# Reordering the work of five interleaved stages, and giving one of them a tile of its own

**Profile.** The page is one execution under the profiler, slowest core; times in us unless marked ns, Lnnn a source line. Parts: engine busy times, 40 slices in busy tenths (PEclk is TensorE's granted clock), DMA queues, the critical chain, the costliest instruction groups (busy, mean ns, idle before and its releaser), DMA issues. The chain is left out here.

```text
span 3209.5 us, 60029 instructions
## 1 busy us (share of the span) xinstructions
PE 2694.1 (84%) x22080; PEld 1832.8 (57%) x22080; DVE 2408.0 (75%) x5922; ACT 1487.2 (46%) x2593; POOL 1198.0 (37%) x1761
## 2 busy tenths in 40 slices
PE   0788988888898888889888889888889898889875
PEld 0455555665665556656566656556666556656553
DVE  5577778787777877777777777787777777777754
ACT  0334554444555444455534455544445544455543
POOL 2344333334433343443333443334343333443321
PEclk9999999999999999899989899999889888899987
DMA  3111110111111011111011111101111101111100
GB/s 112 46 44 45 46 36 20 40 44 46 47 45 35 19 44 44 46 46 43 25 29 44 46 46 43 32 21 46 44 46 45 37 14 45 45 46 43 31 16 6
DMA packets 125114, 128.43 MB, mean 40 GB/s; under 512 B 30484, under 2 KB 111768, under 8 KB 124568
## 3 DMA queue, kind: packets, MB, share of 16 engines
q1 hardware_dynamic: 100248, 74.22, 8.4%
q0 software_dynamic: 24576, 50.38, 6.4%
HBM read 18.85 MB, written 4.98 MB: 7 GB/s over the span
## 5 line engine op out<-in xcount | busy, mean ns | idle before, releaser
L803 ACT ACTIVATE probs<-scores 128x768 f32<-128x768 f32 x512 | 402.3, 813 | 291.7 <-PE scores L1542 252.1
L626 POOL TENSOR_TENSOR o_sb<-arena 128x512 f32<-128x512 f32 x128 | 132.9, 1038 | 628.5 <-DVE arena L1094 628.5
L762 ACT ACTIVATE tanh_a<-work 128x512 f32<-128x512 f32 x256 | 152.9, 597 | 425.4 <-PE work L1466 422.3
L1466 PE MATMUL work<-w_k,xh 128*128 128x512 f16 x1024 | 305.2, 380 | 36.3 <-DVE arena L1094 36.3
L1094 DVE SCALAR_TENSOR_TENSOR arena<-tanh_a,work 128x512 f32<-128x512 f32 x256 | 173.0, 685 | 177.2 <-ACT tanh_a L762 177.2
L1540 PE MATMUL scores<-arena 128*128 128x256 f16 (+1 forms) x1024 | 264.9, 268 | 2.8 <-DMA arena<-o_sb 2.8
L1541 PE MATMUL scores<-q,k 70*128 70x256 f16 (+3 forms) x1024 | 254.9, 269 | 0.0
L692 POOL DMA_DIRECT2D q<-o_sb x128 | 69.5, 543 | 446.9 <-ACT o_sb L793 446.7
L1557 PE MATMUL pv<-vs,probs 128*128 128x65 f32 x1024 | 227.0, 309 | 3.0 <-ACT probs L803 2.8
L1558 PE MATMUL pv<-vs,probs 128*128 128x65 f32 x1024 | 227.7, 309 | 0.0
L1559 PE MATMUL pv<-vs,probs 128*128 128x65 f32 x1024 | 226.3, 307 | 0.0
(11 more groups left out here) (334 smaller groups left out, 7310.0 us busy)
## 6 DMA issues: line engine op xcount, KB each, us to landing
arena<-arena SPq DMA_DIRECT2D x512, 64.0 KB, 2.3
arena<-o_sb POOLq DMA_DIRECT2D x512, 64.0 KB, 2.2
k<-arena SPq DMA_DIRECT2D x256, 64.0 KB, 2.1
q<-o_sb POOLq DMA_DIRECT2D x256, 64.0 KB, 2.0
x_load<-in_L_attn_x SPq DMA_DIRECT2D x32, 128.0 KB, 2.1
x_keep<-in_L_attn_x SPq DMA_DIRECT2D x32, 128.0 KB, 2.1
out<-x_keep SPq DMA_DIRECT2D x32, 128.0 KB, 1.8
arena<-in_L_attn_kconv_w SPq DMA_DIRECT2D x1, 2048.0 KB
```

The source lines that it names most:

```text
L626: pool.tensor_tensor(ksq[:, t, lo:lo + HALF], ks[:, t, lo:lo + HALF], ks[:, t, lo:lo + HALF], ALU.mult).then_inc(k_squared.sem, 1)
L762: act.activation(tanh_a[:, n % 2, :], bank[:], ACT.Tanh, scale=0.5).then_inc(tanh_kg.sem, 1)
L803: act.activation(probs[kept][:], score_banks[slot][:, :, 0:3 * P], ACT.Exp).then_inc(scores_read[slot], 1)
L1466: last = pe.matmul(out_ap, lhs(a, j), rhs(b, j), start=start and n == 0, stop=stop and n == total - 1)
```

**Old kernel.**

- median of 3 runs: 3246.93 us (3211.25 to 3259.65)
- profiled execution, its own time: 3211.25 us
- span of the profile: 3209.5 us
- TensorE (PE) matmuls busy: 2694.1 us, 84%
- VectorE (DVE) busy: 2408.0 us, 75%
- ScalarE (ACT) busy: 1487.2 us, 46%
- GpSimd (POOL) busy: 1198.0 us, 37%
- mean granted TensorE clock: 0.916 of full speed

**Reference program.**

```python
# block one
q, k, v = x @ Wq, short_conv(x @ Wk, kconv_w), short_conv(x @ Wv, vconv_w)
q, k = group_rmsnorm(q, qnw, H), group_rmsnorm(k, knw, H)
cum = cumsum(log_sigmoid(x @ Wf + bf))
attn = softmax(causal(q @ k.T * scale + cum[t] - cum[s]))
out = rmsnorm(attn @ v) * onw * silu(x @ Wg) @ Wo
# block two
h = rms(x, n1_w)
q, k, v = rms(heads(h @ wq.T), qn_w), rms(heads(h @ wk.T), kn_w), heads(h @ wv.T)
ao = softmax(causal(q @ k.T / sqrt(8))) @ v @ wo.T;  ao[:, :, :32] = 0
x = x + ao
xf = rms(x, n2_w)
wts = top-2 of softmax(xf @ gate_w.T), normalized
moe = sum(wts[e] * expert_e(xf));  moe[:, :, :32] = 0
return x + moe
```

**Change tried.** The lists of all five rings and engines are put in another order. Block C's root and norm of q and k come earlier in the period, its pads and their turning too; the turning of block A's k and q comes later on PE and ACT; the norm of xf stands ahead of two SiLU stages; `finish` stands ahead of `residual_b`. The residual sum has one tile `x2` instead of an alternating pair; ScalarE copies its first 32 columns from `z` (`keep_head`), and `finish` writes into the tile `xf`.

```diff
-WORK = ([("A", "q00"), ("A", "k00"), ("A", "cum"), ("A", "k01"), ("A", "q01"), ("A", "k10"), ("A", "q10"), ("A", "k11"),
-         ("A", "q11"), ("C", "qk")]
+WORK = ([("A", "q00"), ("A", "k00"), ("A", "cum"), ("A", "k01"), ("A", "q01"), ("A", "k10"), ("C", "qk"), ("A", "q10"),
+         ("A", "k11"), ("A", "q11")]
...
-           ("A", "g00"), ("A", "g01"), ("A", "g10"), ("A", "g11"), ("X", "xT"), ("X", "gate_logits"),
-           ("B", "xfT"), ("B", "route"), ("B", "e1a"), ("B", "e1b"), ("X", "v00"), ("X", "v01"), ("C", "kpT"), ("C", "qpT")])
+           ("A", "g00"), ("A", "g01"), ("A", "g10"), ("A", "g11"), ("X", "xT"), ("X", "gate_logits"), ("C", "kpT"), ("C", "qpT"),
+           ("B", "xfT"),
+           ("B", "route"), ("B", "e1a"), ("B", "e1b"), ("X", "v00"), ("X", "v01")])
...
-        x2s = [z, sb("x2", [P, TT, D])[:]]
+        x2 = sb("x2", [P, TT, D])
...
-        x2_sq = xf
+        x2_sq = ex_out = xf
...
+        x2_head = signal("x2_head", "B", 1)
...
-                x2 = x2s[seg.offset["B"] % 2]
-                pool.tensor_tensor(x2_sq[:], x2, x2, ALU.mult).then_inc(x2_squared.sem, 1)
+                pool.wait_ge(x2_head.sem, seg.of(x2_head, 1))
+                pool.tensor_tensor(x2_sq[:], x2[:], x2[:], ALU.mult).then_inc(x2_squared.sem, 1)
...
-                square_k(1, 0), square_k(1, 1), ("C", square_b), ("C", weight_q),
+                ("C", square_b), ("C", weight_q), square_k(1, 0), ("C", norm_b), square_k(1, 1),
...
-                ("A", lambda s: stack_q(s, 3)), ("C", norm_b), ("E", rstd_f), ("X", rstd_a), ("B", square_x2),
+                ("A", lambda s: stack_q(s, 3)), ("X", rstd_a), ("E", rstd_f), ("B", square_x2),
...
+
+            def keep_head(seg):
+                act.wait_ge(z_ready.sem, seg.at("B", z_ready, TT))
+                act.wait_ge(f_norm.sem, seg.at("B", f_norm, 0))
+                act.activation(x2[:, :, 0:MUTE], z[:, :, 0:MUTE], ACT.Copy).then_inc(x2_head.sem, 1)
...
-                tanh_kg_of("k10"), ("C", copy_hT), project_q("q10"), tanh_kg_of("k11"), project_q("q11"), attend_b(4, 5), ("C", copy_qk), ("B", lambda s: copy_outT_b(s, 0)),
-                attend_b(6, 7), ("E", fetch_gelu), gelu_of("e2a", h2a), gelu_of("e3a", h3a),
-                ("A", lambda s: tanh_of_v(s, 3)), ("B", lambda s: copy_outT_b(s, 1)), turn("kT", k_turned, 0),
-                gelu_of("e0", h0), turn("qT", q_turned, 0), gelu_of("e2b", h2b), ("C", copy_v), turn("kT", k_turned, 1),
-                gelu_of("e3b", h3b), turn("qT", q_turned, 1), gelu_of("e2c", h2c), ("E", fetch_exp), turn("kT", k_turned, 2),
-                turn("qT", q_turned, 2), attend_a(0),
+                ("C", copy_hT), tanh_kg_of("k10"), ("C", copy_qk), attend_b(4, 5), project_q("q10"),
+                ("B", lambda s: copy_outT_b(s, 0)), tanh_kg_of("k11"), project_q("q11"), attend_b(6, 7),
+                ("A", lambda s: tanh_of_v(s, 3)), ("E", fetch_gelu), gelu_of("e2a", h2a), gelu_of("e3a", h3a),
+                ("B", lambda s: copy_outT_b(s, 1)), gelu_of("e0", h0), gelu_of("e2b", h2b), ("C", copy_v), gelu_of("e3b", h3b),
+                turn("kT", k_turned, 0), turn("qT", q_turned, 0), gelu_of("e2c", h2c), ("E", fetch_exp),
+                turn("kT", k_turned, 1), turn("qT", q_turned, 1), turn("kT", k_turned, 2), turn("qT", q_turned, 2), attend_a(0),
...
-                attend_a(4), tanh_kg_of("g00"), tanh_kg_of("g01"),
+                ("B", keep_head), attend_a(4), tanh_kg_of("g00"), tanh_kg_of("g01"),
...
-                ("X", gate), ("B", copy_xfT), attend_a(7), ("B", tanh_e1), ("B", route), ("B", hi_e1), ("B", keep),
-                v_unit(0), v_unit(1), v_unit(2), ("C", copy_k_pads), ("C", copy_q_pads), ("A", turned_y))
+                ("X", gate), ("C", copy_k_pads), ("C", copy_q_pads), ("B", copy_xfT), attend_a(7), ("B", tanh_e1), ("B", route), ("B", hi_e1), ("B", keep),
+                v_unit(0), v_unit(1), v_unit(2), ("A", turned_y))
...
-                x1, z = x1s[seg.offset["C"] % 2], x2s[seg.offset["C"] % 2]
-                if "E" in seg.offset:
-                    dve.wait_ge(out_ready.sem, seg.at("E", out_ready, 1))
+                x1 = x1s[seg.offset["C"] % 2]
+                dve.wait_ge(x2_head.sem, seg.at("C", x2_head, 0))
+                if "B" in seg.offset:
+                    wait_used(dve, seg, ["wo0", "wo1"])
...
-                x2 = x2s[seg.offset["B"] % 2]
...
+                    dve.wait_ge(f_norm.sem, seg.at("B", f_norm, 0))
...
-                    dve.tensor_tensor(x2[:, t, MUTE:], bank[:, 0:D - MUTE], x2[:, t, MUTE:], ALU.add)\
+                    dve.tensor_tensor(x2[:, t, MUTE:], bank[:, 0:D - MUTE], z[:, t, MUTE:], ALU.add)\
...
-                    dve.tensor_scalar(xf[:, t, :], x2s[seg.offset["B"] % 2][:, t, :], rs_f[:, t:t + 1], None, ALU.mult)\
+                    dve.tensor_scalar(xf[:, t, :], x2[:, t, :], rs_f[:, t:t + 1], None, ALU.mult)\
...
-                        acc = x2s[seg.offset["E"] % 2][:, t, MUTE:]
+                        acc = x2[:, t, MUTE:]
...
-                stats(seg, f_stats, lambda t: x2s[seg.offset["E"] % 2][:, t, :], stats_f, mv_f)
+                stats(seg, f_stats, lambda t: x2[:, t, :], stats_f, mv_f)
...
-                ex_out = x2s[seg.offset["E"] % 2]
...
-                    dve.tensor_scalar(ex_out[:, t, :], ex_out[:, t, :], mv_f[:, t, 0:1], rs_x[:, t:t + 1],
+                    dve.tensor_scalar(ex_out[:, t, :], x2[:, t, :], mv_f[:, t, 0:1], rs_x[:, t:t + 1],
...
-                dve.tensor_tensor(x1_keep[:], ex_out, x1_keep[:], ALU.add).then_inc(out_ready.sem, 1)
+                dve.tensor_tensor(x1_keep[:], ex_out[:], x1_keep[:], ALU.add).then_inc(out_ready.sem, 1)
...
-                sum_qk("k", 0, 0), ("C", layernorm_o), ("C", stats_of_b), silu_kg("k01"), ("C", layernorm_b),
-                sum_qk("q", 0, 1), sum_qk("k", 0, 1), silu_kg("k10"), ("C", split_hT), sum_qk("q", 1, 0),
-                silu_kg("k11"), sum_qk("k", 1, 0), sum_qk("q", 1, 1), sum_qk("k", 1, 1), ("A", root_qk),
-                ("A", lambda s: scale_qk(s, 0)), ("A", lambda s: scale_qk(s, 1)), gelu_lo("e2a", h2a), gelu_lo("e3a", h3a),
-                turn("kT", k_turned, 0), turn("qT", q_turned, 0), silu_v(3), gelu_lo("e2b", h2b),
-                turn("kT", k_turned, 1), turn("qT", q_turned, 1), gelu_lo("e0", h0), turn("kT", k_turned, 2),
-                turn("qT", q_turned, 2), gelu_lo("e3b", h3b), ("B", outputs_b), turn("kT", k_turned, 3), turn("qT", q_turned, 3),
-                gelu_lo("e2c", h2c), copy(0), ("C", root_b), copy(1), ("E", lambda s: mix(s, (0, 1, 2, 3))),
-                ("E", stats_of_out), copy(2), ("X", stats_x), ("B", residual_b), ("E", finish), copy(3),
-                silu_kg("g00"), silu_kg("g01"), ("X", layernorm_x), copy(4), silu_kg("g10"), silu_kg("g11"),
-                ("B", normalize_b), ("X", split_xT), copy(5), ("X", gates), ("C", pads), ("B", split_xfT),
-                ("A", lambda s: sum_o(s, 0)), copy(6), ("C", first_norm), ("B", route),
+                sum_qk("k", 0, 0), ("C", layernorm_o), ("C", stats_of_b), silu_kg("k01"), sum_qk("q", 0, 1),
+                ("C", layernorm_b), sum_qk("k", 0, 1), ("C", split_hT), silu_kg("k10"), ("C", root_b),
+                sum_qk("q", 1, 0), sum_qk("k", 1, 0), silu_kg("k11"), sum_qk("q", 1, 1), sum_qk("k", 1, 1), ("A", root_qk),
+                ("A", lambda s: scale_qk(s, 0)), silu_v(3), gelu_lo("e2a", h2a), gelu_lo("e3a", h3a), ("A", lambda s: scale_qk(s, 1)),
+                gelu_lo("e2b", h2b), turn("kT", k_turned, 0), turn("qT", q_turned, 0), gelu_lo("e0", h0), turn("kT", k_turned, 1),
+                turn("qT", q_turned, 1), gelu_lo("e3b", h3b), turn("kT", k_turned, 2), turn("qT", q_turned, 2),
+                ("B", outputs_b), turn("kT", k_turned, 3), turn("qT", q_turned, 3), gelu_lo("e2c", h2c), copy(0), copy(1), ("E", lambda s: mix(s, (0, 1, 2, 3))), ("E", stats_of_out),
+                copy(2), ("X", stats_x), ("E", finish), ("B", residual_b), ("X", layernorm_x), ("C", pads), copy(3), ("C", first_norm),
+                silu_kg("g00"), silu_kg("g01"), ("B", normalize_b), copy(4), silu_kg("g10"), silu_kg("g11"),
+                ("X", split_xT), copy(5), ("X", gates), ("B", split_xfT), ("A", lambda s: sum_o(s, 0)), copy(6), ("B", route),
...
-                scores_of_b(2, 3), values_of_b(0), project_a("k10"), ("C", turn_h), project_a("q10", "k11", "q11"),
-                scores_of_b(4, 5), project_b("qk", 0, 2 * D), values_of_b(1), scores_of_b(6, 7), on_x("e2a", l1),
-                on_x("e3a", e3d, P), project_v(3), values_of_b(2), values_of_b(3),
-                k_unit(0), on_x("e0", up0), q_unit(0), deeper("e2b", l2, "e2a", h2a), project_b("vv", 2 * D, 3 * D),
-                k_unit(1), deeper("e3b", e3u, "e3a", h3a), q_unit(1), deeper("e2c", l3, "e2b", h2b), k_unit(2), q_unit(2),
+                scores_of_b(2, 3), values_of_b(0), taps_of("k10", 0, 2), ("C", turn_h), taps_of("k10", 2, 4),
```

(9 more changed lines are left out.)

**Effect.** The edit cost 3.6% of the run time.

The kernel after takes 3344.06 us in the median, against 3235.48 us before (a median of four executions, where the table above has three). The ratio is 1.036, 95% interval 1.027 to 1.046; it is taken from the fast executions alone, without one of 3657.30 us at a granted clock of 0.712 (kernel after) and one of 3259.65 us (kernel before). By the medians the kernel after is slower by about 109 us, where 80 us less were forecast.

A forecast was written before the change was run, and what follows sets the result against it. DVE and PE were taken to bound a 93 us period in turn, DVE where the change acts. Gains of 5.7 us less about 3 us gave 2.5 us net in 31 periods, 80 us: 3165 us, range 3060 to 3260.

The forecast's parts named there:

- the held bank: Finish ahead of residual_b and behind a second rsqrt on POOL holds the gate projections' work bank: about 2 us lost.
- The sum itself: Per period 5.7 us gained, about 3 us lost: 2.5 us net in 31 periods, 80 us.
- 2.5 us of DVE work moved ahead of the split of xT: Pads and first_norm move ahead of the split on DVE, about 2.5 us of work counted against the gain.
- late transfers: The turning of q starts later on PE, so the stacking transfers may land about 1 us late.
- The wait before the gate logits: PE's longest wait, 3.8 us per period, for DVE to split xT, taken as the limit where the change acts.
- The norm of xf would take 2 us less: DVE's norm, now before the last SiLU stages that POOL's gating waits for, saves an estimated 2 us of 4.03.
- The 1.2 us before the v projection: PE's wait there, 1.2 us per period, goes since silu_v moves ahead of half the scaling.
- The late turning of k and q: On PE the turning of q starts later; the stacking transfers may land about 1 us late.
- the early root: Block C's root fits DVE's 2.63 us idle stretch during ScalarE's tanh, so about 2.5 us of DVE's chain go.
- The half clock: PE at 0.50 clock after the long wait shrinks only if that wait is split; nothing counted, range reaches lower.

**Why the prediction was wrong.**

**The main cause.** The change has two parts: the new order of the lists up to the attention of block A, and everything behind it. The second part made the loss: alone, with the first part as before, the kernel took 3346.1 us, against 3215.3 us for the kernel before beside it (4.1% more), while the first part alone cost 0.6%. In the second part, two placements made it. The work bank of the gate projections is held longer, since `residual_b`, which frees it, stands behind `finish`, and finish behind two powers on POOL. And the turning of the pads takes a bank whose copy stands behind the gate's exponential in ScalarE's list. With the pair of tiles kept (which puts residual_b and the two powers back in their old order) and the pads' turning put back, the kernel took 3232.3 us, 0.9987 (0.9959 to 1.0015) of the kernel before. Each alone brought less: 21 us for the pair, 54 us for the pads, together 112. (The 21 us by itself is within what the kernel before differed by from one group of runs to the next, 3215 to 3246 us.) In the kernel after, PE waits 2.3 us for the held bank and 2.4 us for the pads' copy, in each period.

**The sum itself.** The prediction named three losses: 2 us for the held bank, 2.5 us of DVE work moved ahead of the split of xT, and 1 us for late transfers. It added them to about 3 us, which leaves the 2.5 us out without a reason. With them the sum is 5.7 us less 5.5, or 0.2 us gained per period, some 6 us in all and not 80. That would have been no change, and still not the loss of 109 us.

**The pads were costed on DVE only: the step that failed first.** For their turning the prediction counted nothing. It had missed that the turned pads take the bank which the turning of xf needs, and that ScalarE's copy out of this bank stands behind an exponential whose input DVE makes late. PE waited 2.4 us there in each period. Putting only the turning back, with DVE's work on the pads left early, gave 54 us. What the early DVE work cost by itself no run shows.

**The wait before the gate logits would go: right.** PE's 3.8 us there disappeared. The 1.2 us before the v projection went too, but a new wait of 1.2 us stands before the turning of h (34.4 us over 28 periods), so that this gain was taken back.

**The norm of xf would take 2 us less: right.** It took 2.11 us and not 4.03. A norm of one 128x128 tile takes 0.28 us by itself and 1.9 us or more where POOL works beside it; in the kernel before both tiles of the pair ran beside POOL (medians 1.91 and 2.20 us), in the kernel after one. The Trainium skill's page "SBUF — State Buffer", in "Who interferes with whom", says that VectorE in a 2-port mode contends with GpSimd: whoever issues first gets the port pair they share for the whole instruction, and the other is fully blocked. The trace agrees as to the times: with only this norm moved, POOL's 1.90 us square had started first, 0.08 us ahead, and ended at 1066.63 us; the norm's two tiles ended at 1066.91 us, 0.28 us later, which is the time of one tile alone. The move made the kernel before 1.4% faster (0.9 to 2.0%), 3192.7 us.

**The held bank would cost 2 us: right in size.** PE waited 2.30 us there. DVE had been idle for 2.06 us, for two powers on POOL, as the prediction had said. Which of the two moves holds the bank is not tested alone. The trace points at the swap of the powers: finish's input was ready 1 us before that of the power now ahead of it, and in the kernel before, where finish's power came first, finish began without a wait. The single tile forces only that finish stands ahead of residual_b, and finish takes about 1 us (0.60 and 0.43).

**The late turning of k and q would cost 1 us, and the early root bring 2.5: mis-sized.** In the first part alone the attention's first scores came 3.6 us later, and what the root gave back left the whole part 0.5 us per period slower (95.2 to 95.7 us), where 2.7 us gain were in the sum (2.5 and 1.2, less 1). The path was wrong too: PE hardly waited for late transfers (5.6 us in all, from 300 to 3100 us), but for DVE to empty the banks of the turned k (74.7 us in the same stretch, 29 periods, 2.6 us each).

**The half clock would at worst stay: wrong.** The prediction held that it shrinks if the long wait is split, and counted nothing for it. The wait was split, in one period into gaps of 2.30, 2.39 and 2.24 us within 19 us, and the clock fell there from 2.4 to 1.2 GHz twice. In the mean 22.3 us of each period were at the lower level and not 14.9. PE was busy 2.5 us longer per period with the same matmuls; that is the most that the clock cost directly, of the 4.9 us that a period grew by. The Trainium skill's page "TensorE: Matmul & The Clock Gate", in "Terms", gives the penalty as about the time at the lower rate times the share of pulses left out. By it the 7.4 us more would cost 3.7 us, an estimate; the traces show less, as PE is idle for part of that time.

**The terms were added as if they lay apart.** What one move gave, the next stage waited away. With the pair kept alone, PE came to the turning of x 2.1 us earlier, but the period shrank by 1.2 us, and the time at the lower clock between the turnings of x and xf rose from 4.8 to 8.1 us. With the pads' turning put back as well, the same edit gave 2.0 us. That the clock is what makes the two edits more than additive fits these numbers, but no run holds the clock fixed, so it is argued and not shown.

**What to carry to other kernels.**

A stage moved in one engine's list has to be costed on every engine whose list it crosses: look up who frees the buffer that the next stage takes, and what stands ahead of that release in its engine's list. A stage that frees a bank should not stand behind one that waits for another engine: here two powers on GpSimd kept VectorE idle for 2.06 us with the bank held. Every loss that is named has to be in the sum. And a reordering that is the sum of many moves is best measured move by move: this one held a move worth 1.4% by itself, and the whole cost 3.6%.

**What the runs showed of the hardware.**

TensorE's clock fell although no gap in that stretch was over 2.4 us: after gaps of 2.30 and 2.39 us with work between them, windows of 4 us of the kernel after show 0.61, 1.00, 0.74 and 0.50. Splitting a long wait into several of 2 to 3 us did not keep the clock up; with the early norm alone, one wait of up to 3.0 us came with 15.7 us per period at the lower clock, one of 3.8 us in the kernel before with 14.9, and the three gaps of the kernel after with 22.3.

Two norms on VectorE that take 0.28 us each by themselves took 2.10 us beside one GpSimd instruction of 1.90 us, where the second ran after it, and 4.03 us beside two of 1.90 and 2.17 us.
